# Forming the outputs in the place of z: scale and add on VectorE, shift on ScalarE

## The edit

VectorE now reads z where it lies, scales the convolution result, adds z and writes the sum back over z; ScalarE then adds the shift in place, and SyncE stores from there. The output buffers are gone, and their room gives four more places for z: eight in all. The first two of these hold the last image's z, left by the first stage, and an unused half of `zb`. A place is filled again when its store has landed, which SyncE waits for two images later. The hardware loop of the second stage is unrolled by eight, with eight images unrolled at either end, where it was four. VectorE's two sums of a result are apart now: in the first stage the words are made between them, in the second the scaling and the outer planes.

```diff
+SLOTS = 8
-        tout = zb.ap().rearrange("p a k n -> p (a k) n")
+        z_slot = (zb[:, 1, 0], zb[:, 0, 0], zin[:, 0], zin[:, 1], zin[:, 2], zin[:, 3], zb[:, 0, 1], zb[:, 1, 1])
...
-                pairs(eng, 0, B - 1, lambda i, r, n: emit(i, B - 1 - i, r, n), peel_front=4, peel_back=4, unroll=4)
+                pairs(eng, 0, B - 1, lambda i, r, n: emit(i, B - 1 - i, r, n), peel_front=SLOTS, peel_back=SLOTS,
+                      unroll=SLOTS)
...
+            def refill(i):
+
+                r = i % SLOTS
+                eng.wait_ge(out_stored[r], 16 * (i // SLOTS + 1))
+                if i + SLOTS < B:
+                    load_z(B - 1 - (i + SLOTS), r, 0)
+                elif i + SLOTS - B < RINGED:
+                    load_z(ring_images[i + SLOTS - B], r, 1)
...
+                if half == 0:
+                    for i, b in enumerate(range(B - 1, -1, -1)):
+                        eng.wait_ge(out_ready, i + 1)
+                        eng.dma_start(out_v[b, 0], z_slot[i % SLOTS]).then_inc(out_stored[i % SLOTS], 16)
+                        if i >= 2:
+                            refill(i - 2)
...
+                    for i, b in enumerate(tail):
+                        eng.wait_ge(out_ready, B + i + 1)
+                        if b in ring_images:
+                            k = ring_images.index(b)
+                            eng.dma_start(out_v[b, 1], tail_z(b)).then_inc(out_stored[k % SLOTS], 16)
+                            if 2 <= k < RINGED - SLOTS + 2:
+                                refill(B + k - 2)
+                        else:
+                            eng.dma_start(out_v[b, 1], tail_z(b)).then_inc(resident_stored, 16)
...
         @block.scalar
...
+                def shift_out(i, z):
+
+                    wait_alone(eng, scaled_ready, first + i + 1)
+                    eng.activation(z, z, ACT.Identity, bias=c1[:, half:half + 1]).then_inc(out_ready, 1)
 
                 def turn_out(i, b, r, n):
-
-                    wait_alone(eng, out_stored[r], 16 * (first // 4 + n))
-                    eng.activation(tout[:, r], s_all[:, b], ACT.Identity, bias=c1[:, half:half + 1],
-                                   scale=a1[:, half:half + 1]).then_inc(tout_ready, 1)
-                    if half == 0:
-                        copy_first(1, i, plane_banks(4 * (r % 2)))
-                        copy_second(1, i, plane_banks(4 * (r % 2)))
-                        if in_batch(i - 1):
-                            square(1, i - 1, b + 1)
...
+                    if half == 1:
+                        shift_out(i, tail_z(b))
+                        return
+                    copy_first(1, i, plane_banks(4 * (r % 2)))
+                    copy_second(1, i, plane_banks(4 * (r % 2)))
+                    shift_out(i, z_slot[r])
+                    if in_batch(i - 1):
+                        square(1, i - 1, b + 1)
...
         @block.vector
...
                 if in_batch(b - 2):
-                    results(0, b - 2, b - 2, 4)
+                    add_outer(0, b - 2, b - 2, 4)
                 if in_batch(b):
...
                     make_words(b, par)
+                if in_batch(b - 2):
+                    add_second(0, b - 2, b - 2)
+                if in_batch(b):
                     wait_alone(eng, words_ready, b + 1)
-                    wait_count(eng, conv_done[0], PLANES * (b - 1))
-                    make_planes(b, par)
+                    wait_alone(eng, conv_done[0], PLANES * (b - 1))
+                    inner_planes(b, par)
+                    outer_planes(b, par)
...
+                def scale_out(b, z):
+
+                    eng.scalar_tensor_tensor(z, s_all[:, b], a1[:, one], z, op0=ALU.mult,
+                                             op1=ALU.add).then_inc(scaled_ready, 1)
+
                 def turn_out(i, b, r, n):
-                    if half == 0 and in_batch(i + 2):
-                        wait_alone(eng, conv_done[1], PLANES * (i + 1))
-                        make_planes(b - 2, (r + 1) % 2)
                     if half == 0:
-                        results(1, i, b, 4 * (r % 2))
-                    wait_alone(eng, tout_ready, first + i + 1)
...
+                        if in_batch(i + 2):
+                            wait_alone(eng, conv_done[1], PLANES * (i + 1))
+                            inner_planes(b - 2, (r + 1) % 2)
+                        add_outer(1, i, b, 4 * (r % 2))
+                        if isinstance(i, int) and i < 2:
+                            eng.wait_ge(z_stored[1 - i], 16 * (B // 2))
+                        elif not isinstance(i, int) or slot_loads(r, n):
+                            wait_alone(eng, z_loaded[r], slot_loads(r, n))
+                        scale_out(b, z_slot[r])
+                        if in_batch(i + 2):
+                            outer_planes(b - 2, (r + 1) % 2)
+                        wait_alone(eng, scaled_ready, i + 1)
+                        add_second(1, i, b)
+                        return
...
-                    eng.tensor_tensor(tout[:, r], tout[:, r], z, ALU.add).then_inc(out_ready, 1)
+                    scale_out(b, tail_z(b))
```

More of the change, by code:

```diff
@@ L272, in build @@
         s_ready = [sem(f"s_ready{o}") for o in range(KT)]
-        z_loaded = [sem(f"z_loaded{i}") for i in range(4)]
+        z_loaded = [sem(f"z_loaded{i}") for i in range(SLOTS)]
         late_loaded, late_x_loaded = sem("late_loaded"), [sem(f"late_x_loaded{i}") for i in range(LATE_X)]
-        tout_ready, out_ready = sem("tout_ready"), sem("out_ready")
-        out_stored = [sem(f"out_stored{i}") for i in range(4)]
+        scaled_ready, out_ready = sem("scaled_ready"), sem("out_ready")
+        out_stored, resident_stored = [sem(f"out_stored{i}") for i in range(SLOTS)], sem("resident_stored")
         for e in (nc.sync, nc.scalar, nc.gpsimd, nc.tensor, nc.vector):
@@ L319, in output_turns, with slot_loads, tail_z @@
             if half == 0:
-                pairs(eng, 0, B - 1, lambda i, r, n: emit(i, B - 1 - i, r, n), peel_front=4, peel_back=4, unroll=4)
+                pairs(eng, 0, B - 1, lambda i, r, n: emit(i, B - 1 - i, r, n), peel_front=SLOTS, peel_back=SLOTS,
+                      unroll=SLOTS)
             else:
                 for i, b in enumerate(tail):
-                    emit(i, b, i % 4, i // 4)
+                    emit(i, b, None, None)
+        def slot_loads(r, n):
+            return 16 * n if r < 2 else 16 * (n + 1)
+        def tail_z(b):
+            if b in ring_images:
+                return z_slot[ring_images.index(b) % SLOTS]
+            return late_y[:, b] if b < LATE_Y else late_x[:, b - LATE_Y]
         @block.sync
@@ L404, in load_z @@
             def load_z(b, r, half):
-                eng.dma_start(zin[:, r], z_dram[b, half]).then_inc(z_loaded[r], 16)
+                eng.dma_start(z_slot[r], z_dram[b, half]).then_inc(z_loaded[r], 16)
+            def refill(i):
[5 more added lines that the diff above has]
+                    load_z(ring_images[i + SLOTS - B], r, 1)
             first_unread = [slot * 2 * N // WORDS for slot in range(LATE_X)]
@@ L418, in _ @@
                     eng.wait_ge(z_ready, 4 * B)
-                    for r in range(4):
+                    for r in range(2, 6):
                         load_z(B - 1 - r, r, 0)
@@ L422, in _ @@
                     eng.wait_ge(words_ready, B)
+                    for r in (6, 7):
+                        load_z(B - 1 - r, r, 0)
                     for i in range(LATE_Y):
@@ L427, in _ @@
                             load_late_x(slot)
[L429 to L432, removed]
-                    if half == 0:
-                        load_z(b - 4 if i + 4 < B else ring_images[r], r, int(i + 4 >= B))
+                if half == 0:
[4 more added lines that the diff above has]
+                            refill(i - 2)
                         if b - 2 in first_unread:
                             load_late_x(first_unread.index(b - 2))
[L437 to L442, removed]
+                    refill(B - 2)
+                    refill(B - 1)
+                else:
+                    for i, b in enumerate(tail):
+                        eng.wait_ge(out_ready, B + i + 1)
+                        if b in ring_images:
+                            k = ring_images.index(b)
+                            eng.dma_start(out_v[b, 1], tail_z(b)).then_inc(out_stored[k % SLOTS], 16)
+                            if 2 <= k < RINGED - SLOTS + 2:
+                                refill(B + k - 2)
+                        else:
+                            eng.dma_start(out_v[b, 1], tail_z(b)).then_inc(resident_stored, 16)
+            for r in range(SLOTS):
+                eng.wait_ge(out_stored[r], 16 * (B // SLOTS + len(range(r, RINGED, SLOTS))))
+            eng.wait_ge(resident_stored, 16 * (B - RINGED))
         @block.gpsimd
@@ L613, in _ @@
                 eng.wait_ge(norm1_ready, half + 1)
-                for i in range(2):
```

(35 more changed lines are left out.)

## What the kernel has to compute

```python
# layer 0
f = softmax(theta_x @ phi_x); y = f @ g_x
wy = conv1x1(y, Ww, bw)
z = batch_norm(wy) * gamma + beta + x
# layer 1
y = conv3x3(sign(z), alpha * sign(weights))       # 256 -> 256 channels, padding 1
yhat = (y - mu) * rsqrt(var + EPS)                # mu, var over batch, rows, columns
out = yhat * gamma1 + beta1 + z
```

## Baseline

| | before |
|---|---|
| median of three runs | 1511.93 us (1510.13 to 1514.19) |
| profiled execution, its own time | 1512.75 us |
| span of its trace | 1510.9 us |
| busy TensorE / VectorE / ScalarE | 1391.1 / 1328.2 / 1189.0 us |
| busy GpSimd | 438.3 us |
| DMA | 358.08 MB, mean 237 GB/s |
| chain that ended last | PE 86%, DVE 6%, issue 3%, DMA 3%, ACT 2% |

### One profiled run, no edit

The page is one execution under the profiler, slowest core; times in us unless marked ns, Lnnn a source line. Parts: engine busy times, 40 slices in busy tenths (PEclk is TensorE's granted clock), DMA queues, the critical chain, the costliest instruction groups (busy, mean ns, idle before and its releaser), DMA issues.

```text
span 1510.9 us, 30669 instructions
## 1 busy us (share of the span) xinstructions
PE 1391.1 (92%) x9148; PEld 823.9 (55%) x9148; DVE 1328.2 (88%) x2202; ACT 1189.0 (79%) x1740; POOL 438.3 (29%) x395
## 2 busy tenths in 40 slices
PE   5999999999999999999999989869999999999920
PEld 2666666666666666666666656544444444444400
DVE  5888899989998998998899998868888888999976
ACT  5888888888888888888888877736777777877876
POOL 4444345444444443454344443210000000000000
PEclk9999999999999999999999999979999999999965
DMA  6998888888888888988898898959999996666689
GB/s 191 193 202 208 210 215 210 209 217 206 213 206 216 203 208 208 222 200 210 212 218 206 211 231 188 223 142 342 328 319 333 330 325 257 237 239 241 241 321 388
DMA packets 656453, 358.08 MB, mean 237 GB/s; under 512 B 605600, under 2 KB 606496, under 8 KB 656160
## 3 DMA queue, kind: packets, MB, share of 16 engines
q1 hardware_dynamic: 656416, 357.63, 86.2%
HBM read 122.69 MB, written 83.89 MB: 137 GB/s over the span
## 4 chain that ended last, share of the span: by engine, by line
PE 86%; DVE 6%; issue 3%; DMA 3%; ACT 2%; POOL 0%; SPq 0%; DVEq 0%; ACTq 0%
PE psum L1083 21%; PE psum L997 21%; PE psum L923 14%; PE psum L924 14%; PE psum L925 14%; DMA out<-zb 2%; PE psum L969 2%; DVE p L706 1%; DVE p L710 1%; ACT zb L620 1%; DVE zb L914 1%; ACT raw L598 0%; DVE zb L849 0%; POOL tp L460 0%; DMA wwst<-wwT 0%
## 5 line engine op out<-in xcount | busy, mean ns | idle before, releaser
L706 DVE TENSOR_SCALAR_CACHE_REDUCE p<-psum 128x1024 f32<-128x1024 f32 x256 | 312.3, 1220 | 82.5 <-PE psum L997 82.5
L997 PE MATMUL psum<-tp 128*128 128x512 f16 x1536 | 375.0, 380 | 5.0 <-POOL tp L460 5.0
L710 DVE SCALAR_TENSOR_TENSOR p<-p,rden 128x1024 bf16<-128x1024 f32 x256 | 362.3, 1415 | 4.3 <-ACT p L521 3.8
L545 ACT ACTIVATE p<-psum,shift 128x1024 f32<-128x1024 f32 x256 | 284.7, 1112 | 91.1 <-DVE p L706 90.4
L521 ACT ACTIVATE p<-p,rden 128x1024 f16<-128x1024 f32 x256 | 293.9, 1148 | 71.3 <-DVE rden L689 69.9
L923 PE MATMUL psum<-pT,g 128*128 128x256 f16 x1024 | 279.5, 273 | 22.5 <-issue 20.3
L925 PE MATMUL psum<-pT,g 128*128 128x256 f16 x1024 | 279.7, 273 | 0.0
L924 PE MATMUL psum<-pT,g 128*128 128x256 bf16 x1024 | 279.6, 273 | 0.0
L997 PEld LDWEIGHTS psum<-tp 128*128 128x128 f16 x1536 | 147.9, 98 | 165.1 <-POOL tp L460 5.1
L474 POOL TENSOR_TENSOR y<-y 128x256 f16<-128x256 f32 x128 | 97.3, 761 | 453.6 <-DVE y L720 453.6
L468 POOL TENSOR_TENSOR x<-x 128x512 bf16<-128x512 f32 x126 | 193.8, 1538 | 23.4 <-ACT x L541 23.3
(11 more groups left out here) (133 smaller groups left out, 2272.4 us busy)
## 6 DMA issues: line engine op xcount, KB each, us to landing
xb<-x SPq DMA_DIRECT2D x32, 1024.0 KB, 8.3
z_scratch<-zb SPq DMA_DIRECT2D x32, 1024.0 KB, 10.3
out<-zb SPq DMA_DIRECT2D x64, 512.0 KB, 3.0
x<-x SPq DMA_DIRECT2D x31, 1024.0 KB, 5.8
xb<-z_scratch SPq DMA_DIRECT2D x44, 512.0 KB, 4.7
y_scratch<-y SPq DMA_DIRECT2D x32, 512.0 KB, 2.9
yb<-y_scratch SPq DMA_DIRECT2D x32, 512.0 KB, 5.4
words<-z_scratch SPq DMA_DIRECT2D x17, 512.0 KB, 5.5
```

The lines of the kernel that those rows point to most:

```text
L545: eng.activation(p32[:, t % 2], S[t % 2].rearrange("p a n -> p (a n)"), ACT.Exp, bias=shift[:, t % 2:t % 2 + 1], scale=SCORE_F, accum_out= ...
L706: eng.tensor_scalar(p32[:, t % 2], S[t % 2].rearrange("p a n -> p (a n)"), -SCORE_F, None, ALU.mult, ALU.min, accum_out=shift[:, t % 2:t % ...
L710: eng.scalar_tensor_tensor(p16_lo[:, nt % RING], p32[:, nt % 2], rden[:, nt % 2:nt % 2 + 1], p16[:, nt % RING, 0], op0=ALU.mult, op1=ALU.s ...
L997: last = eng.matmul(S[t % 2][:, h], tp16[:, par, 0, stat, rows], tp16[:, par, 1, mov, h * HALF:(h + 1) * HALF], start=(stat == 0 and mov = ...
```

## Forecast, written ahead of the run

The prediction took a new VectorE-ScalarE loop to bound the second stage and transfers to bound the tail. Its terms, +13 +2 -3 -5 = +7 us, gave 1518 us, with a range of 1506 to 1527.

## Timing with the edit

The kernel needs nearly the same time, 0.29% more.

The changed kernel is slower: 1516.15 us (median of 15 runs, 1512.97 to 1519.15) against 1511.12 us in the same session, a ratio of 1.0029 with a 95% interval of 1.0022 to 1.0037. The forecast was 1518 us.

The account below looks back on a forecast made before the run.

Parts of the forecast that it names:

- +13 us for the second stage: Second stage: the new loop across VectorE and ScalarE lengthens its images, looped and unrolled, adding 13 us.
- +2 at its end: End of the second stage: the last squares wait behind the last shift, adding 2 us.
- -3 in the first stage: First stage: reordering removes VectorE's 0.43 us wait for its own sum; credited about 0.1 us an image, 3 us.
- -5 in the tail: Transfer-bound tail: eight places instead of four bring four loads of 0.52 MB in earlier, 2.1 MB or 5 us.
- a ring between VectorE and ScalarE: Second stage: sum, scale and add, shift, square, next image's plane copy, next sum; members together 5.6 us without hand-over losses.
- The ring's size: Second stage: 6.2 us for 16 looped images, 5.6 for 16 unrolled, against 5.56 and, for eight unrolled before, 5.2.
- The two hand-overs between the engines: Second-stage loop: both VectorE-ScalarE hand-overs now block; a blocked wait costs 0.2 to 0.4 us.
- The 5.34 us that the forecast gave for TensorE's 24 matmuls: Second-stage loop before the change: 5.34 us with a short stall, against 5.56 us an image, so VectorE is the limit.
- The strongest other side: Second stage: ScalarE runs far enough ahead, VectorE drops under TensorE's 5.2 us, 6 us return, about 1497 us; faster 0.19.

## Afterwards

### Why the prediction was right

The forecast was 1518 us, slower, and 1516.15 us was measured against 1511.12. The mechanism was right; three of its sizes were off. The sum forecast was +13 us for the second stage, +2 at its end, -3 in the first stage and -5 in the tail. The single traces show +10.1, +2.2, -1.7 and -6.8. Two of the misses made the forecast too high, by 2.9 and 1.8 us, and the first stage took 1.3 us of that back; so part of the closeness is luck.

**The main cause: a ring between VectorE and ScalarE.** Adding the shift last, on ScalarE, made VectorE's first sum of the next image depend on this image's scale and add. The ring is: VectorE's sum out of PSUM, its scale and add, ScalarE's shift, its square of the image before, its copy of the next image's first plane, VectorE's next sum. In the second stage the time from the first to the last of the 32 sums rose from 165.8 to 175.9 us. With one member taken out of the ring, by letting ScalarE square ahead of the shift, that stretch fell to 158.7 us and the kernel from 1.0029 to 0.9923 of the time before, with all of the rest of the change in place. So the ring cost about 17 us of the second stage, and it turned a gain into a loss. With it open TensorE was busy for 158.64 of 159 us and set the pace.

**The ring's size was put too high.** The forecast had 6.2 us an image for the 16 images in the loop and 5.6 us for the 16 unrolled, 13 us in all (its own figures add up to 13.8); measured were 5.92 and 5.43 us, and 10.1 us. The step that failed was adding durations as they stand in rows. VectorE started scale and add 1.20 us after a sum listed with 1.30 us, and ScalarE the square 1.06 us after a shift listed with 1.15 us: on one engine the listed time of an instruction overlapped the next one's. What counts is start to start. The two hand-overs between the engines were forecast at 0.2 to 0.4 us each, from a single row with 0.43; they took 0.12 us (scale to shift) and 0.46 us (copy to sum), so neither was right, and that they add up to the 0.6 us allowed is luck. The 5.34 us that the forecast gave for TensorE's 24 matmuls are read from the first start to the last end: start to start they take 5.18 us, and the stall of about 0.2 us stands behind them.

**The end of the second stage was right.** The last squares now wait behind the last shift: 8.9 us from the last sum to the norm's last step, where it was 6.7; forecast 2 us more, measured 2.2. With the square put ahead of the shift it was 7.6.

**The first stage gave nothing, where 3 us were forecast.** The step that failed was that removing VectorE's wait of 0.43 us for its own sum would shorten the image. The wait was gone, and two images took 16.01 us as before. With the two sums set apart alone, and all else as it was, it was 16.00 us, and VectorE waited 14.7 us in 25 images for ScalarE's signs. The sign words had moved ahead of the second sum, and VectorE reached them before their input, ScalarE's signs, was there. The 1.7 us by which the second stage's first sum came earlier are no gain of this step: 1.1 us come from the second stage's new order, in which neither VectorE's outer planes nor ScalarE's first output stand ahead of that sum, and the rest is within the scatter of single executions. What does set 16.0 us was not tried by itself. The traces of both kernels show TensorE starting the second half of a convolution some 0.3 us after VectorE's first sum of an earlier image has ended (1184.19 after 1183.88 us in the changed kernel), and in the program that half waits for that sum. Moving the second sum and the words behind it would leave such a limit as it is; that this is the limit is argued, not shown.

**The same edit in the second stage was worth more than the forecast said.** VectorE's two sums of a result were set apart, so that other work stands between them. The forecast put this down as a help for the first stage and as 6 us in the second, had the ring not been there. Alone in the kernel before, it took that kernel to 0.9948 of its time (0.9931 to 0.9966): the stretch of 32 sums went from 165.8 to 157.7 us, VectorE's 5.56 us an image in the loop became 5.18 on average, and TensorE ran 816 matmuls without a gap. The change had this gain in it, and the ring hid it.

**The tail gained 6.8 us, where 5 us were forecast.** The reason was right: the tail is bound by transfers, and four loads of z left it. With those four loads put back, eight places kept, the tail took 57.2 us, as in the kernel before (57.5), against 50.7. The size was too low because only the 2.1 MB at the full rate were counted (5 us). By the traces the tail moved 21.49 MB before and 19.64 MB after; these 1.85 MB are 4.4 us at 418 GB/s, less than the four loads, as some of the early ones still arrived in the tail. The other 2.4 us are time in which the transfers had not run at the full rate, in good part at the tail's start, when the stores are not there yet: 313 GB/s in about its first six microseconds, where it was 200 before and 152 with the loads put back. The Trainium skill, in "DMA: Bandwidth & Descriptors", section "Where 436 GB/s comes from", gives 435 GB/s as the ceiling of the ports into SBUF, and says that transfers between HBM and SBUF are bound by HBM at about 358 GB/s. The 417 to 421 GB/s of the tail's middle, on one core, agree with the first and lie above the second; here the measurement decides.

**The strongest other side was named rightly.** It was that ScalarE would run far enough ahead for the ring not to bind, with 1497 us. In the changed kernel it did not. When the ring was opened by letting ScalarE square ahead of the shift, the time was 1497.44 us. That it fits to half a microsecond is luck: the forecast's parts were 6 us of the second stage, 3 of the first and 5 of the tail, and that kernel's trace has 7.1 us of the second stage, none of the first stage's loop, and 5.4 us of the tail.

### What to carry to other kernels

When a last step moves from one engine to the other, write down the ring it closes: from one instruction to the same instruction of the next image, through every engine's order, start to start. If that exceeds the busiest engine's own time per image, the ring is the limit although no engine is full; then look for a member that can move out of it without changing any result, as the square could here. As the two stages here show, a wait taken from an engine is worth time only where that engine was the limit, and only if its next input is already there.

### What the runs showed of the hardware that was not expected

A wait that blocks took far longer in this kernel's hardware loop than in its unrolled images. Between ScalarE's copy and VectorE's sum it was 0.46 us in the loop and 0.03 us unrolled, in the same kernel. VectorE's wait for its own first sum shows the same; timeline of the kernel before, unrolled:

```profile
1441.58 0.10 DVE L810 DVE_READ_ACCUMULATOR partial<-psum,wproj 128x1 f32 x1
1441.72 0.69 DVE L816 TENSOR_TENSOR s_all<-partial,m_second 128x1024 int16<-128x1024 int16 x1
```

The second sum starts 0.04 us after the first has ended; in the loop it was 0.43 us. The code of the two differs in more than the loop. In the loop a wait compares a semaphore with a register's value and not with a constant, and the program's helper for waits (`wait_alone`) follows it with an increment of a spare semaphore, which it leaves out in unrolled code. Three such waits stand ahead of the first sum (0.46 us), two ahead of the second (0.43 us) and one ahead of the shift (0.12 us, and 0.03 us unrolled). Whether the register compare, the increment or the number of waits takes the time was not tried.

The Trainium skill, in "VectorE: DVE Perf Modes", section "The DRAIN you can't avoid", measured that a semaphore after each of a chain of copies cost nothing extra. Here a wait had a price in either code: VectorE started scale and add, which nothing held up, 0.10 us ahead of the listed end of the sum before it; a sum that waited started 0.04 us behind that end unrolled, and 0.43 us in the loop. With the two sums set apart alone, the loop's image became about 0.4 us shorter; for this loop the measurement decides.
